# Layer 0 of an edge kernel: gathered rows and products stay in PSUM, and VectorE's finishing step moves between the halves

## Chip, cores and metric

The kernel runs on one core of one Trainium2 chip. The metric is the device time of one execution in microseconds (us); lower is better. Engines: TensorE (PE, with its weight loads PEld), VectorE (DVE), ScalarE (ACT), GpSimd (POOL), and SyncE (SP), whose queue issues most transfers.

## What is computed

Two graph layers over 6250 nodes and 200000 edges, sorted by `dst`. Each layer normalizes the nodes, maps them, forms a product per edge, sums the products by the other end of the edge, and gates the result. For layer 0, per edge (`xs`, `xv` are the mapped rows of node `dst`, 64 scalars and 32 vectors of 3; sums go to node `src`):

```python
rhat = edge_attr / norm(edge_attr);  sh1 = sqrt(3) * rhat
w = relu(edge_feature @ W_fc1) @ W_fc2
w0, w1, w2, w3, w4 = split(w, [64, 128, 160, 192])
xs, xv = s[dst], v[dst]
out0a = w0 * xs
out0b = w3 * dot(xv, sh1) / sqrt(3)
out1a = (w1 * xs)[:, :, None] * sh1[:, None, :]
out1b = w2[:, :, None] * xv
out1c = w4[:, :, None] * cross(xv, sh1) / sqrt(2)
agg = segment_sum(concat(out0a, out0b, out1a, out1b, out1c), src) / 32
```

followed by two matrix products of `agg` (96 to 96, 128 to 32 per component). Layer 1 is of the same kind with the ends exchanged.

## The kernel before

The 200000 edges are 200 groups of 8 tiles of 125 edges. `i` counts pairs of groups and `b` is the group's place in the pair, so the group is n = 2i + b; most buffers exist twice, by `b`. One function, `edge_phase`, serves both layers. Each engine runs its own program, written out by hand, and they meet at semaphores. At run time one of two variants is chosen. With the inputs at hand layer 0 runs `program(True)` (x_window: the rows of x come from 64-row windows of the table, picked by a product with a 0/1 matrix `hot`), and layer 1 runs `windows()`, another path with its own code.

Layer 0, per group:

- SP loads features `ef` (`load_early`), unit vectors `vec` (`load_vectors`), the row numbers `row_of` (`load_rows`), two table windows `xw` (`load_window`, which waits until the products on the older window are done) and behind it the 128 copies of the keys, `keyrow`, with `key` (`load_keys`, for the group before).
- TensorE (L1225 to L1361) works in slots of one group, each of four rounds of two tiles. A round is: `map_pair` of the round before, `turn` (six transposes of the messages), then for the group two ahead one round of `weights_and_x` (L1259), then `sum_pair` (L1301), which adds rows of the same key, for an older group. In the first round of a slot `fc1_of` (L1225) makes the hidden layer in bank 0. `weights_and_x` makes the w (224 columns) of two tiles in one row half of the array, and between them the x (160 columns) of two tiles in the other half (`X_ROUNDS` gives which). w has banks 1 and 2, x bank 7.
- ScalarE copies everything out of PSUM: `hidden` (L1459), `turned_out` (L1491, L1492), `weights` (L1477, two tiles a copy), `x_out` (L1483, into `xg`), `mapped_out` (L1499), `sums_out` (L1511, L1512, into `outs`, after the scatters of two groups before).
- VectorE (L1610 to L1718): `products` waits for all of the group's x and w in SBUF, then makes the messages in two halves of four tiles (`half_products`, 13 instructions each, L1638 to L1653) with `hot_of` (L1606) for the next group between them; then `finish` (L1655: adds vector parts to the mapped rows of two groups before; `sum_pair` waits for it), a copy of the vectors, `slots` (where to scatter) and `same_keys` (L1671: compares keys; needs `keyrow`).
- GpSimd (L1177) only scatters: eight indirect transfers a group that add rows of `outs` to one of four accumulators in memory; each waits for the one four before it.

Half products read w and x from SBUF and keep `y`, `d`, `cross` and `dd` in SBUF. Semaphores `w_ready` (two), `x_ready`, `x_psum`, `turned_psum`, `messages` order them.

## Time and profile before

| | us |
|---|---|
| median of 3 runs | 5731.71 (5726.72 to 5733.42) |
| profiled execution | 5731.62 |
| its span | 5729.8 |

| engine | busy us | share of the span |
|---|---|---|
| PE | 4988.7 | 87% |
| PEld | 4161.2 | 73% |
| DVE | 4230.9 | 74% |
| ACT | 2938.5 | 51% |
| POOL | 4314.5 | 75% |

The page gives one execution's busy time by engine, then by slices of the span. Lines name an instruction's line in the kernel, engine, operation and tiles (output <- inputs). Register and semaphore instructions aren't counted as busy. A matmul of 32-bit numbers stands in the trace as two passes. A time in square brackets at the end of a row is the idle time of that engine just before, and what ended it; "issue" means that the profile shows nothing that was waited for.

### The profile page before, as it was taken

The page shows a single profiled execution, that of the slowest core. Times are in us where ns is not written, and L with a number is a line of the kernel's source. Part 1 is how long each engine was busy: PE and PEld are TensorE (multiplying, and loading weights), DVE is VectorE, ACT ScalarE, POOL GpSimd, SP SyncE. Part 2 cuts the span into 40 slices and gives each one's busy share as a digit, 9 for nine tenths or more (in the row PEclk, how much of TensorE's full clock was granted, in tenths as well). Part 3 has the DMA queues.
Part 4 walks back from the last instruction along what each step waited for, and adds up shares of the span by engine and source line. Part 5 has one row for each costly group of instructions (what it writes and reads, how often), then busy time and mean ns, then how long its engine had stood idle before and what let it go on. Part 6 is the DMA issues. An engine that isn't in the chain of part 4 may idle for free. (4 is left out here: it accounts for less than half of the span.)

```text
span 5729.8 us, 165972 instructions
## 1 busy us (share of the span) xinstructions
PE 4988.7 (87%) x54556; PEld 4161.2 (73%) x54556; DVE 4230.9 (74%) x9948; ACT 2938.5 (51%) x8755; POOL 4314.5 (75%) x3297
## 2 busy tenths in 40 slices
PE   4899999999999999999999983688888888888884
PEld 2688888888888888888888872566666666666663
DVE  6677787777778877777787766577766666776766
ACT  3577777777777777777777754222222222222221
POOL 3388888888888888888888881677777777777773
PEclk8899999999999999999999996899999999999997
DMA  7477777766676766767777665444444444444444
GB/s 246 97 140 119 119 119 119 119 116 117 117 119 119 119 119 117 117 116 119 119 119 119 119 91 186 106 102 101 101 101 101 101 101 101 101 101 101 101 100 141
DMA packets 661358, 671.37 MB, mean 117 GB/s; under 512 B 211354, under 2 KB 595570, under 8 KB 661300
## 3 DMA queue, kind: packets, MB, share of 16 engines
q0 software_dynamic: 312160, 305.25, 35.8%
q1 hardware_dynamic: 349140, 365.45, 22.5%
q8 instruction: 24, 0.39, 0.0%
q14 instruction: 34, 0.28, 0.0%
HBM read 449.05 MB, written 221.31 MB: 117 GB/s over the span
## 5 line engine op out<-in xcount | busy, mean ns | idle before, releaser
L1177 POOL DMA_INDIRECT acc<-e_outs,e_slot x1600 | 2737.8, 1711 | 604.6 <-issue 267.2
L1212 POOL DMA_INDIRECT e_xg<-table,e_idx x1600 | 1529.5, 956 | 665.4 <-issue 513.6
L1234 PE MATMUL psum<-fc,e_hid 64*125 64x224 f32 x3200 | 819.8, 376 | 78.1 <-ACT e_hid L1459 63.9
L1309 PE MATMUL psum<-e_mapped,e_same 125*125 125x194 f32 x3200 | 739.3, 352 | 13.4 <-ACT e_outs L1512 7.1
L1499 ACT ACTIVATE e_mapped<-psum 125x448 f32<-125x448 f32 x800 | 435.4, 544 | 543.6 <-PE psum L1297 543.6
L1575 ACT ACTIVATE e_mapped<-psum 128x480 f32<-128x480 f32 x200 | 114.2, 571 | 1130.2 <-PE psum L1400 1082.7
L1234 PEld LDWEIGHTS psum<-fc,e_hid 64*125 64x125 f32 x3200 | 529.3, 184 | 226.2 <-issue 219.4
L1755 DVE TENSOR_TENSOR e_msg<-e_xg,psum 125x1024 f32<-125x1024 f32 x200 | 244.3, 1221 | 586.1 <-DMA e_xg<-table,e_idx 304.8
L1309 PEld LDWEIGHTS psum<-e_mapped,e_same 125*125 125x125 f32 x3200 | 498.9, 186 | 242.6 <-issue 192.9
L1240 PE MATMUL psum<-e_xw,e_hot 64*125 64x160 f32 x3200 | 649.1, 323 | 0.0
L1283 PE MATMUL psum<-ident,e_msg 125*128 125x125 f32 (+1 forms) x4800 | 646.2, 270 | 0.0
L1638 DVE TENSOR_TENSOR e_msg<-e_wts,e_xg 125x256 f32<-125x256 f32 x400 | 168.5, 421 | 637.5 <-ACT e_xg L1483 637.5
L1383 PE MATMUL psum<-fc,e_hid 64*125 64x256 f32 x3200 | 445.3, 421 | 213.9 <-DVE e_msg L1764 213.9
L1283 PEld LDWEIGHTS psum<-ident,e_msg 125*128 125x128 f32 (+1 forms) x4800 | 548.1, 143 | 103.9 <-issue 103.9
L1294 PE MATMUL psum<-out_s,e_turned 96*125 96x96 f32 x3200 | 612.5, 273 | 1.5 <-ACT e_turned L1492 1.5
L1492 ACT ACTIVATE e_turned<-psum 128x250 f32<-128x250 f32 x1600 | 613.4, 383 | 0.0
L1297 PE MATMUL psum<-map_yz,e_turned 128*125 128x64 f32 x3200 | 611.5, 273 | 0.0
L1295 PE MATMUL psum<-map_q,e_turned 128*125 128x64 f32 x3200 | 568.6, 259 | 0.0
L1477 ACT ACTIVATE e_wts<-psum 125x448 f32<-125x448 f32 x800 | 435.3, 544 | 239.5 <-PE psum L1234 238.8
L1400 PE MATMUL psum<-e_msg,e_same 125*32 125x64 f32 (+2 forms) x22400 | 553.7, 256 | 1.3 <-DVE e_msg L1764 1.3
L1400 PEld LDWEIGHTS psum<-e_msg,e_same 125*32 125x32 f32 x22400 | 493.4, 111 | 81.6 <-issue 66.8
L1383 PEld LDWEIGHTS psum<-fc,e_hid 64*125 64x125 f32 x3200 | 349.6, 202 | 253.8 <-issue 237.8
(191 smaller groups left out, 10160.6 us busy)
## 6 DMA issues: line engine op xcount, KB each, us to landing
e_ef<-in_ef SPq DMA_DIRECT2D x400, 250.0 KB
e_keyrow<-in_src_row SPq DMA_DIRECT2D x200, 500.0 KB
e_row_of<-in_dst_row SPq DMA_DIRECT2D x400, 125.0 KB
nodes_acc<-acc SPq DMA_DIRECT2D x54, 480.0 KB, 5.8
acc<-e_outs,e_slot POOLq DMA_INDIRECT x1600, 3.7
e_xg<-table,e_idx POOLq DMA_INDIRECT x1600
acc<-e_mapped SPq DMA_DIRECT2D x200, 96.0 KB
e_xw<-table SPq DMA_DIRECT2D x400, 40.0 KB
```

Source lines behind the costliest of these rows:

```text
L1177: pool.indirect_dma_start(k.acc[layer][j % ACCS], bass.IndirectOffsetOnAxis(ap=slot[b][:, j:j + 1], axis=0), outs[b][:, j, :], None, compu ...
L1212: pool.indirect_dma_start(xg[b][:, j, :], None, k.table[layer], bass.IndirectOffsetOnAxis(ap=idx_in[b][:, j:j + 1], axis=0)).then_inc(gath ...
L1234: return nc.tensor.matmul(w_ps[q % 2][0:P, j * WCOLS:(j + 1) * WCOLS], hid[b][half:half + 64, cols:cols + P], fc2[half:half + 64, 0:WCOLS] ...
L1240: return nc.tensor.matmul(x_ps[0:P, m * CH:(m + 1) * CH], hot[b][half:half + NEAR, cols:cols + P], xw[b][half:half + NEAR, :], start=True, ...
L1283: ins = nc.tensor.transpose(turned_ps[j][0:size, c * P:(c + 1) * P], msg[b][:, 2 * q + j, lo:lo + size], k.ident[0:P, 0:P])
L1294: nc.tensor.matmul(to[:, 0:96], turned[j][0:96, 0, :], out_s[:, :], start=True, stop=True)
L1295: nc.tensor.matmul(to[:, 96:160], turned[j][:, 1, :], k.map_q[layer][:, :], start=True, stop=True)
L1297: ins = nc.tensor.matmul(to[:, 160:224], turned[j][:, 2, :], k.map_yz[layer][:, :], start=True, stop=True)
L1309: ins = nc.tensor.matmul(sums_ps[0:P, j * SUMS:(j + 1) * SUMS], same[b][:, 2 * q + j, :], row, start=True, stop=True)
L1383: ins = nc.tensor.matmul(all_w_ps[0:P, col:col + SIGNED], hid[b][rows, t * P:(t + 1) * P], fc2[rows, :], start=True, stop=True)
L1400: ins = nc.tensor.matmul(agg_ps[QUARTER * q:QUARTER * (q + 1), to:to + cols], hots[b][:, 2 * q + t, comp, :], msg[b][:, 2 * q + t, of:of + ...
L1492: nc.scalar.activation(turned[j][:, 1:3, :].rearrange("c m e -> c (m e)"), turned_ps[j][:, P:3 * P], ACT.Copy).then_inc(turned_ready, 1)
```

## The change

Only layer 0's edge stage changes in what is executed, and the last step of the unit vectors.

- **x stays in PSUM.** `x_out` is gone. x gets two banks (6 and 7, 256 columns a tile, four tiles); `half_products` reads x there, writes `Y` into the free columns beside it and parts of `D` over the vector part of x, and then signals `x_used`. TensorE's x of the next half waits for `x_used`. The x of a group is now made in the slot before it is used (`nodes_of`, halves in rounds 0 and 2), no longer with w two groups ahead.
- **Two tiles at once.** `weights` makes the w of two tiles, one in each row half, and `nodes_of` the x of two tiles, one in each row half, in rounds 0 and 2, four tiles each. ScalarE copies the w of four tiles in one instruction.
- **A bank shared.** The hidden layer is written into w's first bank, in round 1 of the slot before the one that uses it; features are loaded three groups ahead.
- **VectorE.** `finish` stands between the halves, `hot_of` behind the second. Two of the 13 instructions are merged and one is split; the order within a half changes.
- Tiles of layer 0 are handled in the order 0, 1, 4, 5, 2, 3, 6, 7 (`tile_at`), so the unit vectors are stored in that order, by four instructions a chunk through two buffers.

The core of the diff:

```diff
+def tile_at(layer, place):
+    if layer:
+        return place
+    return 4 * (place // 2 % 2) + 2 * (place // 4) + place % 2
...
-        w_ps, turned_ps, mapped_ps, sums_ps, x_ps = k.banks[1:3], k.banks[3:5], k.banks[5], k.banks[6], k.banks[7]
+        w_ps, turned_ps, mapped_ps, sums_ps, x_ps = k.banks[0:2], k.banks[2:4], k.banks[4], k.banks[5], k.banks[6:8]
+        both_w_ps = k.psum[0:P, 0:2 * BANK].rearrange("p (u c) -> p u c", u=2)
+        all_x_ps = k.psum[0:P, 6 * BANK:8 * BANK].rearrange("p (t c) -> p t c", c=X_COLS)
...
                 def load_window(i, b):
                     if due(i):
-                        sp.wait_ge(x_psum, (i * 2 + (b - 1)) * len(X_ROUNDS))
+                        for half in (0, 1):
+                            sp.wait_ge(x_psum[half], half_of(i, b, 0) - 2)
...
                 def fc1_of(i, b):
+                    last = before(i, b)
                     pe.wait_ge(features[b], (i + 1) * 16)
-                    if due(i) or b:
-                        pe.wait_ge(hid_ready[1 - b], i + b)
-                    nc.tensor.matmul(hid_ps[:, 0:4 * P], fc1[:, :], ef_in[b][:, :], start=True,
+                    if exists(last[0]):
+                        pe.wait_ge(w_ready, half_of(*last, 0) + 1)
+                    nc.tensor.matmul(w_ps[0][:, 0:4 * P], fc1[:, :], ef_in[b][:, :], start=True,
...
+                def weights(i, b, r):
+                    ahead = (i, b) if r == 0 or not inside(*after(i, b)) else after(i, b)
+                    pe.wait_ge(hid_ready[ahead[1]], ahead[0] + 1)
+                    if due(i) or b or r:
+                        pe.wait_ge(w_ready, half_of(i, b, r))
                     for j in (0, 1):
+                        for half in (0, 1):
+                            cols, rows = (2 * r + j) * P, slice(64 * half, 64 * half + 64)
+                            ins = nc.tensor.matmul(w_ps[half][0:P, j * WCOLS:(j + 1) * WCOLS],
+                                                   hid[b][rows, cols:cols + P], fc2[rows, 0:WCOLS],
+                                                   start=True, stop=True)
...
+                def nodes_of(i, b, h):
+                    if h == 0:
                         pe.wait_ge(window_in[b], (i + 1) * 32)
                         pe.wait_ge(hot_ready, i * 2 + (b + 1))
+                    if due(i) or b or h:
+                        pe.wait_ge(x_used, half_of(i, b, h))
+                    for j in (0, 1):
+                        for half in (0, 1):
+                            cols, rows = (2 * h + j) * P, slice(NEAR * half, NEAR * half + NEAR)
+                            ins = nc.tensor.matmul(x_ps[half][0:P, j * X_COLS:j * X_COLS + CH],
+                                                   hot[b][rows, cols:cols + P], xw[b][rows, :],
+                                                   start=True, stop=True)
...
                         turn(i, b, q)
-                        next_weights(q)
+                        if x_window and q % 2 == 0 and inside(*after(i, b)):
+                            nodes_of(*after(i, b), q // 2)
+                        if inside(i + 1, b):
+                            ahead(i + 1, b, q)
...
-                def x_out(i, b, r):
...
                     half_products(i, b, 0)
-                    if x_window and not last:
-                        hot_of(i + 1, b)
-                    half_products(i, b, 1)
+                    if exists(i - 1):
+                        finish(i - 1, b)
+                    half_products(i, b, 1)
+                    if x_window and inside(i + 1, b):
+                        hot_of(i + 1, b)
...
+                    if x_window:
+                        X, Y, D = all_x_ps[:, :, 0:CH], all_x_ps[:, :, CH:X_COLS], all_x_ps[:, :, S_CH:CH]
...
+                    tt(MV[:, :, :, 0:32], V, bc(W[:, :, W_VV:W_SV], 2, 3), ALU.mult)
+                    tt(Y, V, bc(W[:, :, W_CROSS:WCOLS], 2, 3), ALU.mult).then_inc(level, 1)
+                    tt(M[:, :, 0:192].rearrange("p g (h c) -> p g h c", h=2)[:, :, :, 0:S_CH],
+                       bc(X[:, :, 0:S_CH], 2, 2),
+                       W[:, :, 0:192].rearrange("p g (h c) -> p g h c", h=2)[:, :, :, 0:S_CH], ALU.mult)
                     reached(1)
+                    tt(DD, V[:, :, 0, :], bc(e[:, :, 0], 2, V_CH), ALU.mult)
+                    tt(D[:, :, 1:3, :], V[:, :, 1:3, :], bc(e[:, :, 1:3], 3, V_CH), ALU.mult).then_inc(level, 1)
...
+                    tt(DD, DD, D[:, :, 2, :], ALU.add).then_inc(x_used, 1)
+                    dve.wait_ge(x_used, n + 1)
                     tt(M[:, :, 64:96], DD, W[:, :, W_DOT:W_CROSS], ALU.mult).then_inc(messages[b], 1)
```

## Rows read from the trace of the kernel before

**Rows 1.** The page, first part: busy us, share of the span, instructions by engine.
```profile
PE 4988.7 (87%) x54556; PEld 4161.2 (73%) x54556; DVE 4230.9 (74%) x9948; ACT 2938.5 (51%) x8755; POOL 4314.5 (75%) x3297
```

**Rows 2.** By stretch (layer 0, 1): us; PE, PEld, DVE, ACT, POOL busy; clock; DMA; GB/s.
```profile
500.00:1000.00 500.00, 488.73 (x3777) 414.55 (x3776) 397.70 (x1053) 366.63 (x1145) 424.61 (x248) 1.00 0.70 118
4000.00:5000.00 1000.00, 835.09 (x14495) 687.64 (x14496) 698.16 (x1370) 209.44 (x489) 748.24 (x784) 0.96 0.41 101
```

**Rows 3.** Timeline of GpSimd: start us, us, engine, line, operation, tiles [idle before].
```profile
2006.15 1.54 POOL L1177 DMA_INDIRECT acc<-e_outs,e_slot  x1 [0.30 <-issue]
...
2014.07 1.69 POOL L1177 DMA_INDIRECT acc<-e_outs,e_slot  x1 [0.30 <-issue]
...
2018.14 1.89 POOL L1177 DMA_INDIRECT acc<-e_outs,e_slot  x1 [0.30 <-issue]
...
3454.68 1.54 POOL L1177 DMA_INDIRECT acc<-e_outs,e_slot  x1 [0.30 <-DMA acc<-e_outs,e_slot]
```

**Rows 4.** Groups by line, 1500 to 2500 us: busy us, mean ns | idle before.
```profile
L1177 POOL DMA_INDIRECT acc<-e_outs,e_slot x496 | 850.4, 1714 | 151.3 <-issue 84.7 <-DMA acc<-e_outs,e_slot 66.6
```

**Rows 5.** Timeline of VectorE over one group.
```profile
2009.39 0.43 DVE L1638 TENSOR_TENSOR e_msg<-e_wts,e_xg 125x256 f32<-125x256 f32 x1 [3.19 <-ACT e_xg L1483]
...
2013.87 0.47 DVE L1606 TENSOR_SCALAR e_hot<-e_row_of,near_rows 128x500 f32<-128x500 int32 x1
...
2018.07 0.55 DVE L1651 TENSOR_TENSOR e_msg<-e_cross 125x384 f32<-125x384 f32 x1
2018.53 0.28 DVE L1653 TENSOR_TENSOR e_msg<-e_dd,e_wts 125x128 f32<-125x128 f32 x1
2018.74 0.95 DVE L1660 TENSOR_TENSOR e_by_e<-e_mapped,e_kept 125x768 f32<-125x768 f32 x1
...
2021.10 1.20 DVE L1671 TENSOR_TENSOR e_same<-e_keyrow,e_key 125x1000 f32<-125x1000 int32 x1
```

**Rows 6.** Timeline of TensorE: one round, and the stop in the slot's first.
```profile
2003.63 0.45 PE L1234 MATMUL psum<-fc,e_hid 64*125 64x224 f32 x1
...
2004.01 0.30 PE L1240 MATMUL psum<-e_xw,e_hot 64*125 64x160 f32 x1
...
2004.15 0.30 PE L1240 MATMUL psum<-e_xw,e_hot 64*125 64x160 f32 x1
...
2004.58 0.92 PE L1309 MATMUL psum<-e_mapped,e_same 125*125 125x194 f32 x4
2005.34 0.35 PE L1294 MATMUL psum<-out_s,e_turned 96*125 96x96 f32 x2
...
2008.28 0.92 PE L1309 MATMUL psum<-e_mapped,e_same 125*125 125x194 f32 x4
...
2012.33 0.45 PE L1234 MATMUL psum<-fc,e_hid 64*125 64x224 f32 x1 [0.33 <-ACT e_hid L1459]
```

**Rows 7.** Timeline of ScalarE: the last copy of two turned tiles.
```profile
2004.11 0.40 ACT L1492 ACTIVATE e_turned<-psum 128x250 f32<-128x250 f32 x1
```

**Rows 8.** Timeline of SP's queue: a window's and a group's key loads being issued.
```profile
2009.47 1.90 SPq L1059 DMA_DIRECT2D e_xw<-table  x2
2011.57 0.43 SPq L1038 DMA_DIRECT2D e_keyrow<-in_src_row  x1
```

**Rows 9.** Busy time by stretch, as rows 2, while those loads land.
```profile
2012.00:2018.00 6.00, 5.67 (x45) 4.96 (x46) 5.90 (x20) 4.52 (x15) 5.23 (x3) 1.00 0.98 229
```

**Rows 10.** Layer 1's timelines of GpSimd, VectorE, TensorE, and two groups by line.
```profile
4006.76 0.95 POOL L1212 DMA_INDIRECT e_xg<-table,e_idx  x1 [0.31 <-issue]
...
4006.68 0.95 DVE L1758 TENSOR_TENSOR e_msg<-e_xg,psum 125x768 f32<-125x768 f32 x1
...
4000.54 2.00 PE L1383 MATMUL psum<-fc,e_hid 64*125 64x256 f32 x16 [1.10 <-DVE e_msg L1764]
...
L1212 POOL DMA_INDIRECT e_xg<-table,e_idx x784 | 749.9, 957 | 252.1 <-issue 252.1
...
L1663 DVE TENSOR_TENSOR e_mapped<-e_mapped,e_by_e 125x768 f32<-125x768 f32 x62 | 59.4, 958 | 2.1
```

More of the change, by code:

```diff
@@ L52 @@
 SUMS = 2 * 97
-X_ROUNDS = ((4, 5), (6, 7), (0, 1), (2, 3))
+X_COLS = 256
 NEAR = 64
@@ L188, with plus, inside @@
 CHUNKS = 4
+def tile_at(layer, place):
+    if layer:
+        return place
+    return 4 * (place // 2 % 2) + 2 * (place // 4) + place % 2
+def plus(i, b, n):
+    return i + (b + n) // 2, (b + n) % 2
+def inside(i, b):
+    return not isinstance(i, int) or 0 <= 2 * i + b < GROUPS
 class Setup:
@@ L1308, in sum_pair, with ahead, slot @@
                         row = mapped[b][:, 2 * q + j, :].rearrange("p (h c) -> p h c", h=2)[:, :, 0:97]
-                        ins = nc.tensor.matmul(sums_ps[0:P, j * SUMS:(j + 1) * SUMS], same[b][:, 2 * q + j, :],
+                        ins = nc.tensor.matmul(sums_ps[0:P, j * SUMS:(j + 1) * SUMS],
+                                               same[b][:, tile_at(layer, 2 * q) + j, :],
                                                row, start=True, stop=True)
                     ins.then_inc(sums_psum, 1)
-                def pairs(i, b, next_hidden, next_weights):
+                def ahead(i, b, q):
+                    if q % 2 == 0:
+                        weights(i, b, q // 2)
+                    elif q == 1 and inside(*after(i, b)):
+                        fc1_of(*after(i, b))
+                def slot(i, b):
                     one = before(i, b)
@@ L1355, in both @@
                         slot(i, b)
-                loop(pe, 0, LAST, both, peel=2)
+                fc1_of(0, 0)
                 for b in (0, 1):
-                    slot(LAST, b, ahead_too=False)
+                    for q in range(4):
+                        ahead(0, b, q)
+                    if x_window:
+                        nodes_of(0, 0, b)
+                loop(pe, 0, LAST - 1, both, peel=2)
+                both(LAST - 1)
+                both(LAST)
                 map_pair(LAST, 1, 3)
@@ L1555, in both @@
                         slot(i, b)
-                loop(act, 0, LAST, both, peel=2)
+                if layer == 1:
+                    act.wait_ge(e0_in, 16)
+                hidden(0, 0)
                 for b in (0, 1):
-                    slot(LAST, b, ahead_too=False)
+                    for q in range(4):
+                        ahead(0, b, q)
+                loop(act, 0, LAST - 1, both, peel=2)
+                both(LAST - 1)
+                both(LAST)
                 mapped_out(LAST, 1, 3)
@@ L1711, in program @@
                 loop(dve, 0, LAST, both, peel=2)
-                both(LAST, last=True)
+                both(LAST)
                 finish(LAST, 0)
```

264 lines of the change are left out of this document (107 added, 157 removed).

## The prediction

> **What bounds the kernel now.** I read the page's engine shares first, then the busy times by stage, and then, inside the stage that the change touches, each engine's timeline over one group of 1000 edges. The shares alone mislead: TensorE 87%, GpSimd 75%, VectorE 74% [rows 1] are means over layers with different limits. Layer 0's edge stage runs until its last scatter at 3454.68 [rows 3], more than half of the span; in it TensorE is busy 489 of 500 us at a granted clock of 1.00, in layer 1 835 of 1000 at 0.96 [rows 2]. Layer 1's code path (windows) and the node phases hardly change, so the sum is about layer 0 alone.
>
> A group takes 16.13 us there: 496 scatters, eight to a group, fall into 1000 us [rows 4]. Two engines have no room in it. TensorE runs from block to block; its one real stop is 0.33 us for ScalarE's e_hid [rows 6]. GpSimd has no room either, and that is easy to miss, because the page calls it 75% busy: every scatter of L1177 has the same 0.30 us in front of it, also where no other engine runs any more (the last one), so this is the cost of issuing it. 850.4 us busy and 151.3 us before them make up the whole 1000 us [rows 4]. A scatter takes 1.54 us at its shortest and 1.71 in the mean. The reader should lay VectorE's timeline beside it: the scatter of 2006.15 (1.54) has VectorE idle (its 3.19 us wait ends at 2009.39); the one of 2014.07 took 1.69 and L1606 ran until 2014.34; the one of 2018.14 took 1.89 and L1651 ran until 2018.62 [rows 3, 5]. All three fit one rule: 0.12 us after its start the scatter reads its slots, and if VectorE is then in an instruction, it waits for that one's end (0.15 and 0.36 us here). The delays come to 8 x (1.71 - 1.54) = 1.4 us a group, over a floor of 8 x 1.84 = 14.75. In layer 1 a gather of 0.95 us starts at 4006.76 inside L1758 (4006.68 to 4007.63), which reads one operand from PSUM, and takes no longer than the mean of its kind, 957 ns [rows 10]. So instructions with both operands in SBUF delay a scatter, one with a PSUM operand does not.
>
> VectorE works 16.13 - 3.19 = 12.94 us a group and then waits for ScalarE's copy of x [rows 5]. It isn't a bound now.
>
> **TensorE, part by part.** Before, each of four rounds has two w and two x tiles side by side, 0.95 us from the first w to the sums (2003.63 to 2004.58): w sets the length, x lies under it [rows 6]. After, two w tiles run side by side, and two x tiles. An x pass follows the last in 0.14 us (2004.01, 2004.15) [rows 6], so four passes of two tiles cost 0.56 us. That two row halves with equal work run side by side is seen in layer 1: 16 passes of 256 columns in 2.00 us [rows 10]; in single file at x's pace (0.14 us for 160 columns) they would need 3.6. So a half group costs 0.95 + 0.56 = 1.51 instead of 1.90, a group 0.78 less. x and w now stand back to back, which could save one change of tile form a half, up to 0.2 us each: gain 0.78 to 1.2. The first layer's product is issued a slot earlier and in another round, so the 0.33 stop goes. Against it, the fourth round has nothing left between the transposes and the sums, and ScalarE's last e_turned copy ends at 2004.51, 0.88 us after the transposes made way at 2003.63, where the sums give 0.76 of cover (2004.58 to 2005.34) [rows 6, 7]: 0.2 us, 0.1 to 0.4. TensorE alone: 16.13 - 0.78 - 0.33 + 0.2 = 15.2, at best 14.8.
>
> **GpSimd.** Its code is unchanged, but eleven of the thirteen products of a half now have a PSUM operand. Left with two SBUF operands, or with no PSUM operand at all: the subtraction and the last product of each half (L1651 0.55, L1653 0.28), hot 0.47, finish (L1660 0.95, L1663 0.96), same_keys 1.20, and small ones between them (2018.74 plus 1.91 to 2021.10: 0.45 us), together some 6 us a group instead of 12.94 [rows 5, 10]. In proportion the delays fall from 1.4 to 0.65 us. They could fall to 0.2 (scatters slip between), or stay near 1.4, since the longest instructions are those left. 14.75 + 0.65 = 15.4; bounds 14.95 and 16.1. **This is above TensorE's 15.2, so GpSimd sets the pace: 15.4.** A scatter that uses an instruction with PSUM input and PSUM output (Y, D) beside it has no row; by its reads it belongs to the harmless kind. The Trainium skill (SBUF — State Buffer, Who interferes with whom) says that a VectorE instruction with at most one SBUF input keeps off the interface that GpSimd shares; the gather row agrees, and no row here shows it for an output in PSUM.
>
> **VectorE and ScalarE.** Half for half VectorE keeps 13 instructions and the same columns (two products merged, one split), 4.48 us from 2009.39 to the next step at 2013.87 [rows 5]. Operands in PSUM: L1758 (768 columns, one operand in PSUM) takes 0.95 us in layer 1, L1663 (768, both in SBUF) 0.96 [rows 10], so I take no extra; writing into PSUM has no row, between -0.03 and +0.1 us for each of two. Against this stands the Trainium skill (VectorE: DVE Perf Modes, The TRN2 errata): 120 fixed cycles for a PSUM source against 58. By that, 22 instructions a group would cost about 1.4 us more (an estimate from the page), VectorE 14.4 us a group, still under 15.4; 0.95 beside 0.96 speaks against it. ScalarE loses four x copies and turns four w copies into two longer ones; it is busy 367 of 500 us here [rows 2] and off the path. The wait for x (3.19 us) goes, but it covers nothing that counts: late next are the scatters.
>
> x now stays in PSUM in one copy, which adds a ring: the x block of a half waits until VectorE is done with the half before (x_used). Behind that waiting TensorE stand the w products, sums and maps. Half a group is 7.7 us, so after an x block (0.85 with its drain) TensorE has some 6.8 us of other work until the next; VectorE needs 4.1 (4.48 less the last product) to x_used. Hidden, with over 2 us to spare; finish (about 1.9) between the halves fits into the same room, as half plus finish is 6.4 of 7.7.
>
> **Moved in SP's queue.** load_keys stands behind load_window, which waits for the group's x. Before, x was made a slot ahead and VectorE needed the key rows 11.7 us after it began on x (2009.39 to 2021.10 [rows 5]). Now the last x block comes right before the second half, and same_keys wants them about 5 us later (4.48 and hot). The trace: x ends about 2008.15 (2004.45 plus a round of 3.70, sums to sums), SP's first window load starts at 2009.47, the key rows at 2011.57 [rows 6, 8]. They are 500 KB (128 x 1000 words), and from 2012 to 2018 the DMA engines are 0.98 busy at 229 GB/s [rows 8, 9]: landed between 2014.2 (alone) and 2018 (with all that was queued), 6 to 9.9 us after x. I take 7.9, as they are first in their queue. So VectorE stands 2.9 us before same_keys, and the ring is: 7.9, same_keys and away 1.4, a half to x_used 4.1, the x block with its drain 0.85: 14.2 us, bounds 12.4 and 16.2. Under 15.4, hidden; if the scatters gave way, this and TensorE would be next.
>
> Setup: four strided products instead of one per chunk of unit vectors, about 0.2 us each in the first node phase beside other work; loads of features three groups ahead: nothing. Both together 0 to 1 us.
>
> **Sum.** (16.13 - 15.4) x 196 groups = 143 us; the last four groups already drain at the floor (1.54 + 0.30). The profiled execution took 5731.62 us for a span of 5729.8, and the median of the runs is 5731.71, so no correction: 5731.6 - 143 = 5588, rounded to **5587 us**.
>
> **Rivals.**
> - *TensorE decides* (0.14): scatters slip between what is left, 14.8 to 15.1 us, 5470 to 5530. For: instructions shorter than a scatter are few. Against: finish is 1.9 us in one piece, as long as a scatter and its issue, so each group meets it.
> - *The key ring decides* (0.15): 15.7 to 16.1 us, 5650 to 5725, say 5690. For: the DMA engines are at 0.98 just then, and a shorter group packs them more. Against: the keys are first in the queue.
> - *No relief* (0.08): PSUM instructions delay scatters all the same, GpSimd stays at 16.1, 5726. Against: L1758 beside the gather.
> - *Slower* (0.13): the same ring beyond the old period. It decides when the key rows land over 9.8 us after the x block (16.13 - 1.4 - 4.1 - 0.85), or earlier if PSUM costs VectorE time. At the bound of 9.9, and 0.7 us a half for PSUM: 16.9 us, 5731.6 + 0.8 x 196 = 5885.
>
> **How the numbers follow.** My forecast (15.1 to 15.7, 5530 to 5650) has 0.50. Faster: 0.50 + 0.14 + 0.15 = 0.79; same (within 0.2%, about what a measurement of this kernel can tell from no change) 0.08; slower 0.13. The range from 5495 to 5735 leaves out the slower case and the low end of the first rival, some 0.18.
>
> **What would show it.** Right: scatters still with 0.30 us before each and no other wait, mean 1.60 to 1.64; TensorE with short stops of which some end at ScalarE's e_outs or at the sums; no wait of VectorE for ScalarE's x; in its place one before same_keys of 2 to 4 us, ended by the key rows. TensorE's x passes 0.14 apart with two tiles side by side. Wrong: GpSimd waiting for e_slot (then TensorE or a ring decides), TensorE waiting at x for VectorE, scatters still at 1.71, or PSUM products longer than their columns.

## The result and the profile after

The changed kernel takes 5675.8 us (median of 7 runs, 5669.1 to 5704.2) where the kernel before takes 5728.3 beside it (7 runs, 5725.9 to 5733.4): a ratio of 0.9914 (95% interval 0.9900 to 0.9928). The profiled execution took 5669.09 us, its span 5667.2, which is 62.6 us less than before. The forecast had 143 us. So the direction was right, and less than half of the gain came.

Where it came from: the last scatter of layer 0 ends at 3397.63 instead of 3456.22 [rows 3], 58.6 of the 62.6 us; the other 4.0 us come after it. First the page's busy time by engine and two stretches, one in each layer (answering rows 1 and 2: stretch, length, busy us of PE, PEld, DVE, ACT, POOL, granted clock, DMA share, GB/s):

```profile
PE 4826.6 (85%) x54556; PEld 4109.7 (73%) x54556; DVE 4208.5 (74%) x9960; ACT 2574.8 (45%) x7555; POOL 4218.9 (74%) x3297
```

```profile
500.00:1000.00 500.00, 470.33 (x3827) 411.66 (x3826) 398.29 (x1063) 314.55 (x974) 416.65 (x252) 0.99 0.71 121
4000.00:5000.00 1000.00, 828.72 (x14539) 683.69 (x14528) 699.16 (x1373) 210.41 (x492) 748.10 (x785) 0.97 0.41 101
```

Layer 1 is as it was. In layer 0 TensorE now has room: 470 busy of 500 us where it had 489, though more groups pass. VectorE works as long as before. The line of GpSimd's scatters from 1500 to 2500 us (answering rows 4), and scatters of two groups with the very last one (rows 3; start, us, idle before in brackets):

```profile
L1215 POOL DMA_INDIRECT acc<-e_outs,e_slot x507 | 841.9, 1661 | 159.6 <-issue 90.5 <-DMA acc<-e_outs,e_slot 58.8 <-DVE e_slot L1698 10.2
```

```profile
2015.07 1.54 POOL L1215 DMA_INDIRECT acc<-e_outs,e_slot  x1 [0.55 <-DMA acc<-e_outs,e_slot]
...
2018.77 1.90 POOL L1215 DMA_INDIRECT acc<-e_outs,e_slot  x1 [0.31 <-DMA acc<-e_outs,e_slot]
2020.97 2.08 POOL L1215 DMA_INDIRECT acc<-e_outs,e_slot  x1 [0.30 <-issue]
2023.36 1.54 POOL L1215 DMA_INDIRECT acc<-e_outs,e_slot  x1 [0.31 <-issue]
...
3396.09 1.54 POOL L1215 DMA_INDIRECT acc<-e_outs,e_slot  x1 [0.30 <-DMA acc<-e_outs,e_slot]
```

The same stretch of VectorE (rows 5):

```profile
2013.54 1.20 DVE L1685 TENSOR_TENSOR e_same<-e_keyrow,e_key 125x1000 f32<-125x1000 int32 x1 [2.51 <-DMA e_key<-in_src_col]
...
2018.70 0.55 DVE L1663 TENSOR_TENSOR e_msg<-e_cross 125x384 f32<-125x384 f32 x1
...
2020.68 0.96 DVE L1677 TENSOR_TENSOR e_mapped<-e_mapped,e_by_e 125x768 f32<-125x768 f32 x1
...
2023.38 0.42 DVE L1655 TENSOR_TENSOR psum<-psum,e_vec 125x256 f32<-125x256 f32 x1
```

A group is eight scatters, so it takes 8 x (841.9 + 159.6) / 507 = 15.80 us. Laid side by side, the two timelines show the rule of the prediction at work: the scatter of 2018.77 reads its slots 0.12 us later, inside L1663, which ends at 2019.25: 0.36 late (1.90 for 1.54). The scatter of 2020.97 meets L1677, which ends at 2021.64: 0.55 late (2.08). The one of 2023.36 meets L1655, which reads PSUM and writes PSUM, and is not late at all: the row that the prediction lacked.

Three rows could be chance, so here are the 1513 scatters from 300 to 3300 us of the changed kernel, sorted by what VectorE is doing 0.12 us after the scatter's start. Beside nothing, 253 scatters take 1.54 us in the mean, and none is over 0.03 us late. Beside instructions with an operand in PSUM, 634 scatters take 1.54, and one is late; 191 of them stand beside one that reads and writes PSUM. Beside instructions without any operand in PSUM, 592 scatters take 1.83 in the mean, and 489 are late. (The other 34 stand beside one of each kind.) In the kernel before, where no product touches PSUM, 1113 of the 1114 scatters beside an instruction are late, and none of the other 371.

The mean scatter of 1.661 is 0.12 over the shortest, 0.96 us a group, where the forecast had 0.65; and one gap in some is 0.55 instead of 0.30, 0.08 us a group (159.6 / 507 against 151.3 / 496).

TensorE's timeline (rows 6): the new block of x and w, and the two kinds of stop that are left:

```profile
2004.41 0.81 PE L1297 MATMUL psum<-e_xw,e_hot 64*125 64x160 f32 x8
2005.05 0.92 PE L1281 MATMUL psum<-fc,e_hid 64*125 64x224 f32 x8
2005.90 0.92 PE L1337 MATMUL psum<-e_mapped,e_same 125*125 125x194 f32 x4
...
2013.87 0.92 PE L1337 MATMUL psum<-e_mapped,e_same 125*125 125x194 f32 x4 [0.63 <-ACT e_outs L1530]
2015.16 0.46 PE L1322 MATMUL psum<-out_s,e_turned 96*125 96x96 f32 x2 [0.37 <-ACT e_turned L1510]
```

The block takes 2005.90 - 2004.41 = 1.49 us (forecast 1.51). The waits from 1500 to 2500 us (total, times, longest):

```profile
DVE e_same L1685 <- DMA e_key<-in_src_col: 136.1, 63, 3.6
ACT e_mass L1529 <- DMA acc<-e_outs,e_slot: 130.7, 55, 4.9
DVE e_msg L1648 <- PE psum L1297: 31.0, 23, 3.3
PE psum L1322 <- ACT e_turned L1510: 23.8, 90, 0.5
PE psum L1337 <- ACT e_outs L1530: 17.9, 22, 1.8
PE psum L1297 <- DVE e_dd L1665: 1.7, 4, 0.5
```

VectorE's wait for ScalarE's x is gone, and one for the key rows stands in its place, as forecast. The second row was not forecast: ScalarE's copy of the sums waits for scatters that have not landed. TensorE's wait for its x space (last row) is nothing.

### The profile page after: what moved, and what is told of

The parts are those of the page before. It is cut to its first block and busy times, and to the rows that moved or that the text cites. A ratio compares the mean times of both kernels' runs of the same rounds, so it can differ in the third digit from the quotient of the medians.

```text
span 5667.2 us, 164404 instructions
## 1 busy us (share of the span) xinstructions
PE 4826.6 (85%) x54556; PEld 4109.7 (73%) x54556; DVE 4208.5 (74%) x9960; ACT 2574.8 (45%) x7555; POOL 4218.9 (74%) x3297
## 5 line engine op out<-in xcount | busy, mean ns | idle before, releaser
L1215 POOL DMA_INDIRECT acc<-e_outs,e_slot x1600 | 2645.0, 1653 | 637.0 <-issue 291.0
L1337 PE MATMUL psum<-e_mapped,e_same 125*125 125x194 f32 x3200 | 706.8, 343 | 102.4 <-ACT e_outs L1530 64.2
L1337 PEld LDWEIGHTS psum<-e_mapped,e_same 125*125 125x125 f32 x3200 | 522.3, 189 | 320.1 <-issue 191.7
L1322 PE MATMUL psum<-out_s,e_turned 96*125 96x96 f32 x3200 | 642.2, 282 | 70.0 <-ACT e_turned L1510 69.2
L1322 PEld LDWEIGHTS psum<-out_s,e_turned 96*125 96x125 f32 x3200 | 507.0, 188 | 155.5 <-ACT e_turned L1510 154.2
L1685 DVE TENSOR_TENSOR e_same<-e_keyrow,e_key 125x1000 f32<-125x1000 int32 x200 | 240.5, 1203 | 426.3 <-DMA e_key<-in_src_col 426.3
L1402 PEld LDWEIGHTS psum<-fc,e_hid 64*125 64x125 f32 x3200 | 346.1, 200 | 254.7 <-issue 240.1
L1492 ACT ACTIVATE e_wts<-psum 125x896 f32<-125x896 f32 x400 | 369.9, 925 | 295.1 <-PE psum L1281 294.8
L1325 PEld LDWEIGHTS psum<-map_yz,e_turned 128*125 128x125 f32 x3200 | 480.2, 190 | 0.0
L1323 PEld LDWEIGHTS psum<-map_q,e_turned 128*125 128x125 f32 x3200 | 480.1, 189 | 0.0
```

Source lines behind the costliest of these rows:

```text
L1215: pool.indirect_dma_start(k.acc[layer][j % ACCS], bass.IndirectOffsetOnAxis(ap=slot[b][:, j:j + 1], axis=0), outs[b][:, j, :], None, compu ...
L1322: nc.tensor.matmul(to[:, 0:96], turned[j][0:96, 0, :], out_s[:, :], start=True, stop=True)
L1323: nc.tensor.matmul(to[:, 96:160], turned[j][:, 1, :], k.map_q[layer][:, :], start=True, stop=True)
L1325: ins = nc.tensor.matmul(to[:, 160:224], turned[j][:, 2, :], k.map_yz[layer][:, :], start=True, stop=True)
L1337: ins = nc.tensor.matmul(sums_ps[0:P, j * SUMS:(j + 1) * SUMS], same[b][:, tile_at(layer, 2 * q) + j, :], row, start=True, stop=True)
L1402: ins = nc.tensor.matmul(all_w_ps[0:P, col:col + SIGNED], hid[b][rows, t * P:(t + 1) * P], fc2[rows, :], start=True, stop=True)
```

## The experiments

**Theory (pace).** In the changed kernel GpSimd sets the pace, and its scatters are held up by VectorE's instructions with operands in SBUF only; the miss is the size of that. **Rivals.** The ring through the key rows (x, products, the compare of keys that waits for them, the next x) holds it; the order of scatters against sums holds it (ScalarE's new wait); TensorE holds it. In the table the group's time is 8 x (busy + idle) / count of the scatter's row from 1500 to 2500 us, "held up" is 8 x (mean - 1.541), "more idle" is what the idle time has over 0.305 a scatter. All three are of this stretch of the profiled execution; the median time is of all runs.

| kernel | median us | ratio to before (95%) | group us | held up | more idle |
|---|---|---|---|---|---|
| before | 5728 to 5740 | | 16.16 | 1.38 | 0.00 |
| changed | 5676 | 0.9914 (0.9900 to 0.9928) | 15.80 | 0.96 | 0.08 |
| e1 scatter order | 5657 | 0.9866 (0.9849 to 0.9882) | 15.75 | 0.98 | 0.00 |
| e2 keys first | 5699 | 0.9933 (0.9916 to 0.9949) | 16.02 | 0.62 | 0.62 |
| e3 order and keys | 5622 | 0.9810 (0.9793 to 0.9826) | 15.61 | 0.78 | 0.05 |
| e5 cut | 5611 | 0.9793 (0.9777 to 0.9809) | 15.50 | 0.43 | 0.30 |
| e12 order and cut | 5590 | 0.9770 (0.9748 to 0.9792) | 15.34 | 0.38 | 0.19 |
| e6 order, keys, cut | 5569 | 0.9721 (0.9705 to 0.9737) | 15.37 | 0.35 | 0.25 |
| e8 x copied to SBUF | 5831 | 1.0179 (1.0162 to 1.0196) | 16.52 | 1.65 | 0.10 |
| e7 finish behind both halves | 7243 | 1.2642 (1.2621 to 1.2663) | 23.90 | 0.32 | 8.81 |

### What TensorE alone would take: half the scatter, in both kernels

```diff
                     pool.indirect_dma_start(k.acc[layer][j % ACCS],
-                                            bass.IndirectOffsetOnAxis(ap=slot[b][:, j:j + 1], axis=0),
-                                            outs[b][:, j, :], None, compute_op=ALU.add).then_inc(added[b][j], 16)
+                                            bass.IndirectOffsetOnAxis(ap=slot[b][0:64, j:j + 1], axis=0),
+                                            outs[b][0:64, j, :], None, compute_op=ALU.add).then_inc(added[b][j], 16)
```

In the changed kernel (e4), expected:

> The changed kernel scattering only rows 0 to 63 of each tile of 125 (layer 0), so the upper rows' sums are left out; a scatter should be clearly shorter than 1.54 us. It shows what is next when GpSimd and its transfers are cheap. Theory Pace and theory Ring: the period falls to TensorE's own, 14.8 to 15.2 us, the time to 5480 to 5560. Theory Keys: ScalarE's wait for landed scatters goes, but the period stays over 15.4, the time over 5590.

Measured: 5494.4 us, ratio 0.9584 (0.9565 to 0.9603). Its scatters, and TensorE's wait that is left, 1500 to 2500 us:

```profile
L1215 POOL DMA_INDIRECT acc<-e_outs,e_slot x535 | 810.9, 1516 | 190.3 <-issue 144.7 <-DMA acc<-e_outs,e_slot 25.3 <-DVE e_slot L1698 20.4
```

```profile
PE psum L1322 <- ACT e_turned L1510: 12.6, 66, 0.2
```

A group takes 8 x 1001.2 / 535 = 14.97 us, inside the 14.8 to 15.2 that the prediction gave TensorE, and the stop that it priced at 0.2 us a group is 12.6 / 67 = 0.19. GpSimd now has idle time, so it isn't the bound here. TensorE isn't what holds the changed kernel at 15.80; the scatters are. Half the rows are half the traffic of the scatters too, so this run alone doesn't part GpSimd from the DMA engines; e5 below does, with all the traffic in less time (DMA share of the stretch 0.73, in the changed kernel 0.71).

In the kernel before (e9, the same lines), expected:

> The kernel before, with each scatter moving only the 64 lower rows of its tile (the sums of the upper rows are left out). It shows what was next behind GpSimd in the kernel before. The changed kernel fell from 15.83 to 14.97 us a group by the same edit. By the rows of before TensorE is busy 489 of 500 us with one stop of 0.33 us a group, so it is next at 15.8 us or a little under: 5650 to 5720. If GpSimd alone held the kernel before and TensorE had room, this would fall like the changed kernel, to 5570 or less, and pairing the tiles on TensorE would have been worth nothing.

Measured: 5734.6 us, ratio 0.9990 (0.9980 to 0.9999). Its scatters, the waits of VectorE for x and of TensorE for e_hid, and the busy times of the stretch (columns as in rows 2):

```profile
L1177 POOL DMA_INDIRECT acc<-e_outs,e_slot x496 | 738.6, 1489 | 262.8 <-DVE e_slot L1684 127.1 <-issue 117.4 <-DMA acc<-e_outs,e_slot 18.3
```

```profile
DVE e_msg L1638 <- ACT e_xg L1483: 192.2, 62, 3.2
PE psum L1234 <- ACT e_hid L1459: 22.5, 62, 0.4
```

```profile
1500.00:2500.00 1000.00, 977.52 (x7553) 829.27 (x7551) 794.94 (x2106) 733.95 (x2294) 737.47 (x496) 1.00 0.50 94
```

Scatters 0.22 us shorter, GpSimd idle for 112 us more, and still 496 scatters in the stretch [rows 4]. TensorE is busy 977.5 of 1000 us, as in the kernel before (977.5), and its one stop, for e_hid, takes the other 22.5: it has no time left. So GpSimd did not set the pace of the kernel before: TensorE's 16.13, stop included, did, and I was wrong to expect a fall at all. GpSimd had no idle time because its delays filled the period: 14.77 of work and 1.38 of delay. From 300 to 3300 us they fall at the same six VectorE instructions in every group (L1606, L1639, L1642, L1645, L1651, L1663). A busy engine whose instructions can stretch is not thereby the bound. The prediction's "no room" and "the delays come to 1.4 us" looked at one number from two sides, and that number was set by another engine.

### The long instructions of VectorE, cut up

```diff
-                    tt(same[b][:, :, :], keyrow[b][0:P, :, :], bc(keys_c, 2, P), ALU.is_equal)
+                    for t in range(0, G, 2):
+                        tt(same[b][:, t:t + 2, :], keyrow[b][0:P, t:t + 2, :], bc(keys_c[:, t:t + 2], 2, P),
+                           ALU.is_equal)
...
-                    tt(vectors, vectors, by_e[:, :, :, :], ALU.add).then_inc(finished, 1)
+                    for h in (slice(0, 4), slice(4, 8)):
+                        ins = tt(vectors[:, h], vectors[:, h], by_e[:, h, :, :], ALU.add)
+                    ins.then_inc(finished, 1)
```

The first instruction of `finish` is cut in the same way. In the changed kernel (e5), expected:

> The changed kernel, with VectorE's longest instructions cut up: the compare of keys in four pieces of two tiles, the two of finish in two pieces of four tiles each. The same columns, eight instructions for three (so VectorE works some 0.3 us longer a group). If a scatter waits for the end of the VectorE instruction that is under way when it reads its slots (and GpSimd sets the pace), shorter pieces delay it less: the mean scatter falls from 1.66 us to about 1.60, and the time by about 8 x 0.05 x 196 = 80 us, to 5590 to 5630. If the keys, ScalarE's wait for the scatters of two groups before or TensorE hold the changed kernel, the scatters get shorter but GpSimd waits longer between them, and the time stays within 15 us of the changed kernel's 5676. If two SBUF operands cost a scatter by VectorE's busy time and not by instruction, scatters stay at 1.66 and the time too.

Measured: 5610.7 us. Its scatters, and the compare of keys:

```profile
L1215 POOL DMA_INDIRECT acc<-e_outs,e_slot x518 | 826.3, 1595 | 177.1 <-issue 100.2 <-DMA acc<-e_outs,e_slot 59.8 <-DVE e_slot L1703 17.1
L1689 DVE TENSOR_TENSOR e_same<-e_keyrow,e_key 125x250 f32<-125x250 int32 x260 | 91.8, 415 | 139.4 <-DMA e_key<-in_src_col 139.4
```

VectorE does the same columns in more instructions and the scatters are held up 0.43 us a group instead of 0.96. The wait for the key rows is as long as ever (139.4). So it is the length of an instruction that a scatter pays for, not how much VectorE works, and pace holds. Of the 0.53 us saved, 0.22 come back as idle time of GpSimd, which now waits for others.

In the kernel before (e10), expected:

> The kernel before, with VectorE's compare of keys cut into four pieces and finish's two instructions into two each (what gave the changed kernel some 65 us). In before the scatters stand at a fixed place against VectorE's work, and only 0.22 of the 1.38 us of delay a group comes from one of these three; the other products, with both operands in SBUF, would delay the scatters as before, and TensorE is close behind at 15.8: 5690 to 5735. If those three long instructions were what made GpSimd slow from the start, 5650 or less, and x in PSUM would not have been needed.

Measured: 5761.0 us, ratio 1.0042 (1.0026 to 1.0059): no gain, a small loss where I had none.

```profile
L1177 POOL DMA_INDIRECT acc<-e_outs,e_slot x492 | 850.3, 1728 | 150.0 <-issue 85.0 <-DMA acc<-e_outs,e_slot 65.0
```

```profile
L1309 PE MATMUL psum<-e_mapped,e_same 125*125 125x194 f32 x982 | 226.3, 352 | 4.9
```

The scatters are held up a little more than before (1.728), still without idle time. The loss is TensorE's: it now stops ahead of the sums (L1309, 4.9 us in 61 stops, in the kernel before none), which wait for VectorE's `finish`. Cut up, `finish` ends 11.42 us after VectorE began on x instead of 11.29, and a group takes 0.11 us more. GpSimd's delays again fill the period (1.50 us for 1.38). So the cut gains nothing where TensorE sets the pace.

### x copied to SBUF again

```diff
+                def x_out(i, b, h):
+                    if due(i):
+                        act.wait_ge(messages[b], i * 2)
+                    for u in (0, 1):
+                        act.wait_ge(x_psum[u], half_of(i, b, h) + 1)
+                    nc.scalar.activation(xg[b][0:P, 4 * h:4 * h + 4, :], all_x_ps[:, :, 0:CH],
+                                         ACT.Copy).then_inc(x_ready, 1)
...
-                    if x_window:
-                        X, Y, D = all_x_ps[:, :, 0:CH], all_x_ps[:, :, CH:X_COLS], all_x_ps[:, :, S_CH:CH]
```

`x_out` runs behind `turned_out` in rounds 0 and 2; TensorE and VectorE wait for `x_ready`. Expected:

> The changed kernel with x copied to SBUF again by ScalarE (two copies of four tiles a group), VectorE reading it there and keeping Y and D in SBUF; the pairing on TensorE, the shared bank and finish between the halves stay. It parts the two gains of the change. If TensorE's pairing made the gain, it stays: 5660 to 5690. If x in PSUM made it, because VectorE's products no longer delay scatters: the scatters go back to 1.69 to 1.71 us, GpSimd to 16.0 us or more a group, and the time to 5700 to 5740 at least, more if ScalarE's copies come late.

Measured: 5830.8 us, above what I expected and slower than the kernel before.

```profile
L1216 POOL DMA_INDIRECT acc<-e_outs,e_slot x485 | 847.2, 1747 | 154.1 <-issue 98.1 <-DMA acc<-e_outs,e_slot 51.1 <-DVE e_slot L1708 4.9
```

With all products in SBUF a scatter takes 1.747 us and GpSimd hardly idles: 16.52 us a group, more than in before. That GpSimd is the bound here, and doesn't only look busy, is seen behind it: ScalarE's copies of the sums wait 196.2 us in 1000 for scatters that have not landed, and TensorE's sums 38.6 us for ScalarE. The rest of the change without x in PSUM costs 100 us; x in PSUM gives 155 us on top of it (5831 to 5676). So the gain is not TensorE's pairing alone. What x in PSUM would give without the pairing, no run shows.

### finish between the halves

In the changed kernel, undone (e7):

```diff
                     half_products(i, b, 0)
-                    if exists(i - 1):
-                        finish(i - 1, b)
                     half_products(i, b, 1)
+                    if exists(i - 1):
+                        finish(i - 1, b)
```

> The changed kernel with one part undone: VectorE's finish behind both halves of the products, as before. It moves, it gets no shorter, so if GpSimd sets the pace by the instructions that delay its scatters, nothing changes: 1.65 to 1.67 us a scatter, within 25 us of 5676. If the place of finish matters (TensorE's sums wait for it, and the x of the next half is asked for before), TensorE's waits for VectorE's finish grow by up to 4 us a group, and the time goes up to 5720 or more.

Measured: 7243.3 us. Neither theory had a number near it; the second had the mechanism, with half the price (up to 4 us a group, where it is 8.1). TensorE and VectorE over one group:

```profile
2006.83 0.92 PE L1337 MATMUL psum<-e_mapped,e_same 125*125 125x194 f32 x4
...
2012.99 0.81 PE L1297 MATMUL psum<-e_xw,e_hot 64*125 64x160 f32 x8
...
2020.28 1.66 PE L1337 MATMUL psum<-e_mapped,e_same 125*125 125x194 f32 x4 [5.72 <-DVE e_mapped L1677]
...
2029.20 0.81 PE L1297 MATMUL psum<-e_xw,e_hot 64*125 64x160 f32 x8
```

```profile
2013.97 0.56 DVE L1648 TENSOR_TENSOR e_msg<-psum,e_wts 125x384 f32<-125x384 f32 x1 [3.26 <-PE psum L1297]
...
2019.26 0.96 DVE L1677 TENSOR_TENSOR e_mapped<-e_mapped,e_by_e 125x768 f32<-125x768 f32 x1
...
2030.19 0.56 DVE L1648 TENSOR_TENSOR e_msg<-psum,e_wts 125x384 f32<-125x384 f32 x1 [7.72 <-PE psum L1297]
```

It is a ring: the second half's x (2012.99), its products, finish (to 2020.2), the sums that wait for it (2020.28), and behind them in TensorE's order the next x (2029.20), for which VectorE waits 7.7 us. With finish between the halves the sums are released before the second x is needed, and the ring is open. The stop has a second price. The stretches before the stop, of the stop, behind it, and later (the column before the DMA share is the granted clock):

```profile
2005.00:2014.00 9.00, 9.00 (x78) 7.94 (x78) 4.39 (x14) 6.51 (x21) 6.45 (x5) 1.00 0.53 52
2014.50:2020.20 5.70, 0.05 (x2) 0.00 (x0) 5.63 (x16) 0.92 (x1) 0.00 (x0) 0.77 0.37 117
2020.30:2027.60 7.30, 7.30 (x31) 7.30 (x32) 2.10 (x6) 2.76 (x9) 4.51 (x3) 0.50 0.46 84
2028.00:2037.50 9.50, 9.50 (x82) 8.43 (x83) 4.36 (x13) 6.49 (x21) 8.07 (x5) 1.00 0.51 52
```

After 5.7 us without work TensorE runs at a granted clock of 0.50, the lower of its two levels (1.2 GHz), for 7.3 us with no gap in its work, and four sums that took 0.92 us at 2006.83 take 1.66. As an estimate, half of 7.3, some 3.6 of the 8 us that a group loses, is clock.

The same move alone in the kernel before (e11):

```diff
                     half_products(i, b, 0)
+                    if exists(i - 1):
+                        finish(i - 1, b)
+                    half_products(i, b, 1)
                     if x_window and not last:
                         hot_of(i + 1, b)
-                    half_products(i, b, 1)
```

> The kernel before, with one part of the change alone: VectorE's finish between the halves of the products, the 0/1 matrix behind them. In before x is made two groups ahead, so TensorE's sums never wait for finish while VectorE waits for x, and the place of finish should not matter: within 30 us of 5730. In the changed kernel, undoing this part cost 1567 us, since there x is asked for only after the half before it. If finish's place is worth something by itself (the sums of the older group can start sooner), it is faster by 1% or more.

Measured: 5725.7 us, ratio 0.9978 (0.9968 to 0.9987). A gain of 0.2%: there the place hardly matters, as expected of a kernel that makes x two groups ahead.

### The order of the scatters and the place of the key loads

The change makes the sums in the order 0, 1, 4, 5, 2, 3, 6, 7, but GpSimd still scatters 0 to 7. ScalarE's second copy of sums, of tiles 4 and 5, must find them scattered for the group two before, and that is the sixth scatter instead of the fourth. e1 scatters in the order of the sums:

```diff
+                    t = tile_at(layer, j)
                     pool.indirect_dma_start(k.acc[layer][j % ACCS],
-                                            bass.IndirectOffsetOnAxis(ap=slot[b][:, j:j + 1], axis=0),
-                                            outs[b][:, j, :], None, compute_op=ALU.add).then_inc(added[b][j], 16)
+                                            bass.IndirectOffsetOnAxis(ap=slot[b][:, t:t + 1], axis=0),
+                                            outs[b][:, t, :], None, compute_op=ALU.add).then_inc(added[b][t], 16)
```

The waits for the scatter four before are renamed alike. Expected:

> The changed kernel with one edit: GpSimd scatters the tiles of a group in the order in which their sums are made (0, 1, 4, 5, 2, 3, 6, 7), accumulators by place in that order. In the changed kernel ScalarE's second copy of sums in a group waits for the fifth and sixth scatter of two groups before, where the kernel before waited for the third and fourth, and it stands there 130.7 us in 1000 (55 waits). Theory Ring (that order closes a ring ScalarE sums - slots - six scatters - landing, two groups long): the 130.7 us go to under 30, the period falls from 15.8 to 15.2 to 15.5 us, the time to 5560 to 5620. Theory Pace (GpSimd's own delays set 15.8 us, whatever the order): the wait moves, the period stays within 0.1, the time 5655 to 5690.

Measured: 5657.0 us, some 19 less than the changed kernel.

```profile
L1216 POOL DMA_INDIRECT acc<-e_outs,e_slot x509 | 846.6, 1663 | 155.2 <-DMA acc<-e_outs,e_slot 79.3 <-issue 73.2 <-DVE e_slot L1699 2.7
```

```profile
ACT e_mass L1530 <- DMA acc<-e_outs,e_slot: 158.8, 110, 4.8
```

In this stretch GpSimd's extra idle time is gone, and the scatters are as long as ever: 15.75 is GpSimd's issue, work and delays, and nothing else. Over the whole layer its idle time falls from 637.0 to 606.3 us. ScalarE's wait stays, as it should behind an engine that sets the pace.

e2 loads the key rows ahead of the window:

```diff
                         load_vectors(i, b)
+                        if exists(before(i, b)[0]):
+                            load_keys(i, b)
                         if x_window and inside(i + 1, b):
                             load_rows(i + 1, b)
                             load_window(i + 1, b)
-                        if exists(before(i, b)[0]):
-                            load_keys(i, b)
```

> The changed kernel with one edit: SP issues the key rows before the row numbers and the table windows, so they don't stand behind the wait for the group's x. VectorE's wait before same_keys (136.1 us in 1000, 2.16 a group) should go in either case. Theory Ring or Pace: VectorE has room, the period moves by under 0.15 us, the time stays 5645 to 5690. Theory Keys (the late keys push VectorE's second half and slots back, and so everything): the period falls to 15.2 to 15.5, the time to 5560 to 5620.

Measured: 5699.0 us, slower than the changed kernel and outside the range of either theory. From 1500 to 2500 us, and TensorE's waits from 300 to 3300:

```profile
DVE e_msg L1648 <- PE psum L1297: 196.8, 123, 8.0
```

```profile
PE psum L1337 <- ACT e_outs L1530: 89.7, 41, 3.1
```

The wait for the key rows is gone, and a wait for x takes its place: the key rows did not hold the kernel. What grows with it is TensorE's stops at ScalarE's sums, 2.2 us each in the mean (in the changed kernel the same wait is 50.4 us in 59 stops); TensorE's granted clock in the layer is 0.97 to 0.98 instead of 0.99 to 1.00. That these two are the whole cost is not shown.

e3 has both edits. Expected:

> Both edits together: scatters in the order of the sums, and key rows ahead of the windows. Theory Ring: as the order alone, with at most 20 us more, 5540 to 5620. Theory Keys: as the keys alone. Theory Pace: 5640 to 5690, GpSimd without a gap other than 0.30 us at a mean scatter of 1.65 us.

Measured: 5622.5 us, better than either, 2.5 us above the range of theory Ring and below that of Pace. TensorE's same wait, 300 to 3300 us:

```profile
PE psum L1338 <- ACT e_outs L1531: 30.2, 47, 2.1
```

So keys first pays only once the scatters run in the order of the sums: then TensorE's stops at ScalarE shrink from 89.7 to 30.2 us. The scatters are also held up less than with the order alone (0.78 for 0.98 us a group); why, no run parts.

### All of it

e6 joins order, keys and cut:

> The changed kernel with three edits: scatters in the order in which the sums are copied out, key rows loaded ahead of the window's rows, and VectorE's three longest instructions cut up. With the first two alone it took 5622, 15.63 us a group, 0.74 us of delay by VectorE among them. GpSimd sets the pace: the delays halve, 15.25 to 15.35 us a group, 5555 to 5575. TensorE is next, and it can't go under 14.97 (with scatters of half the rows), so not under about 5490. If something else held the kernel with the two edits, no better than 5610.

Measured: 5568.7 us (5565.9 to 5574.2), as expected; the fastest of the kernels that do the whole work, 2.8% below the kernel before.

```profile
L1216 POOL DMA_INDIRECT acc<-e_outs,e_slot x522 | 827.3, 1585 | 175.3 <-DMA acc<-e_outs,e_slot 84.5 <-issue 83.7 <-DVE e_slot L1704 7.0
```

e12 is the same with the key rows loaded last:

> The changed kernel with the scatters in the order of the sums and VectorE's three longest instructions cut up, but the key rows loaded last, as the change has them. With all three edits it took 5569, with the cut alone 5611, with the keys' place alone 5699 (the changed kernel itself 5676). It tells what the place of the key loads is worth once the scatters are cheap. If the ring through the key rows is hidden, as forecast at 14.2 us a group, 5560 to 5585, with VectorE's wait for the key rows still some 130 us in 1000. If VectorE's wait for the key rows has become the bound, 5595 or more, no better than the cut alone.

Measured: 5589.6 us, between the two expectations, with one run at 5612.5. VectorE's wait for the key rows is as long as before:

```profile
DVE e_same L1690 <- DMA e_key<-in_src_col: 130.5, 66, 3.9
```

In the stretch of the table the two are alike (15.34 and 15.37), but over the layer e6 is ahead: its last scatter ends at 3296.33, that of e12 at 3311.16. The place of the key loads is then worth some 20 us, not the bound but no longer free.

## Why the prediction was right and wrong

**TensorE: right.** The block of x and w takes 1.49 us, and TensorE 14.97 us a group once the scatters are cheap (e4), with 0.19 for the fourth round. The x space (x_used) costs nothing (1.7 us in 1000). That one change of tile form less saves up to 0.2 us a half, as the prediction allowed, no run shows: the block took 1.49 where 1.51 was forecast without it.

**The rule for the scatters: right.** Every delay read above ends with an instruction that has its operands in SBUF alone, and the count of all scatters bears it out. The part without a row, an output in PSUM, belongs to the harmless kind, as the Trainium skill (SBUF — State Buffer, Who interferes with whom) has it for an instruction with at most one SBUF input outside the 2-port modes; the scatter of 2023.36 agrees, and so do the 191 beside an instruction that reads and writes PSUM, 1.56 us at most. `hot_of`, with one tile and one number a row as inputs, does delay scatters in both kernels (1.69 [rows 3, 5]); whether it ran in such a mode, no run shows.

**The size of the delays: the step that failed.** "In proportion the delays fall from 1.4 to 0.65 us": they fell to 0.96 in the stretch, to 0.90 over the whole layer (8 x (1.653 - 1.541)). Two things are wrong in it. It goes by VectorE's busy time, while a scatter that meets an instruction waits for its rest: a long one is met more often and costs more each time. What was left in SBUF, the compare (1.20) and finish (0.95, 0.96), was the longest. As an estimate, with a scatter falling anywhere, the delay goes with the sum of the squares: 1.20, 0.96, 0.95, twice 0.55, 0.55 and twice 0.29 give 4.34, times 8 / (2 x 15.8) is 1.10 us a group. That is nearer to 0.96 than 0.65 is, if too high; e5 moved the delays by length alone. The trace says the same: from 300 to 3300 us the scatters are 174 us late in all, and 67 of it is spent waiting for the end of the compare, 71 for that of finish. And the starting point, 1.4, was no price at all: it was the slack of GpSimd under TensorE's period (e9, e10), so it says nothing of what VectorE's instructions would cost at another period.

**The waits of GpSimd: the term that was put at nothing.** The prediction took the tile order as a matter of the unit vectors alone. It also parts the order of the sums from that of the scatters. In the stretch shown GpSimd idles 0.08 us a group more, over the whole layer 0.2 (below), and e1 gains 19 us.

Together, by the stretch: 0.96 - 0.65 + 0.08 = 0.39 us a group, 77 us over 196 groups; 5587 + 77 = 5664, and the profiled execution took 5669. That it comes so close is in part luck, because the stretch has fewer waits than the rest of the layer and the gain in the setup (below) is not in the sum. All 1600 scatters, before and after, from the two pages:

```profile
L1177 POOL DMA_INDIRECT acc<-e_outs,e_slot x1600 | 2737.8, 1711 | 604.6 <-issue 267.2
L1215 POOL DMA_INDIRECT acc<-e_outs,e_slot x1600 | 2645.0, 1653 | 637.0 <-issue 291.0
```

The scatters took 92.8 us less. Without the wait ahead of the first one (114.93 and 107.37) GpSimd idled 39.9 us more. The first scatter starts 5.7 us earlier. 92.8 - 39.9 + 5.7 = 58.6 us, which is all that the layer gained. So of the 84 us that are missing from the forecast's 143, the size of the delays has 50 and the waits 40, and the setup gives 6 back.

That the pace is GpSimd's and the next bound TensorE's, e4 and e5 bear out; the rival "TensorE decides" did not happen, nor "no relief".

**What bound the kernel before: half right.** The prediction named two engines without room. For TensorE it is so: e9 shows that TensorE set 16.13. For GpSimd it was read from a line without idle time, and it had 1.38 us of delay to give. As a starting point 16.13 did no harm, since both stood there; the 1.4 that was scaled did.

**VectorE in PSUM: right.** 384 columns with a PSUM operand and a PSUM output, beside the same product in SBUF in the kernel before (1500 to 2500 us):

```profile
L1649 DVE TENSOR_TENSOR psum<-psum,e_wts 125x384 f32<-125x384 f32 x126 | 70.1, 556 | 0.0
```

```profile
L1640 DVE TENSOR_TENSOR e_y<-e_xg,e_wts 125x384 f32<-125x384 f32 x124 | 68.4, 552 | 0.0
```

4 ns, so the larger fixed cost that the Trainium skill (VectorE: DVE Perf Modes, The TRN2 errata) gives for a PSUM source doesn't show here.

**The key rows: right, with an edge.** The wait is 136.1 / 63 = 2.2 us (forecast 2.9), and hidden in the changed kernel (without it, in e2, the time does not fall); once the scatters run in order it costs some 20 us (e12 beside e6).

**finish: half right.** "Fits into the same room" holds. But the step took its place for a matter of room; it opens a ring that would cost 1567 us.

**Setup: a small gain, not a small loss.** The first scatter starts at 223.03 instead of 228.72; which part of the change brings that, no run parts:

```profile
228.72 1.66 POOL L1177 DMA_INDIRECT acc<-e_outs,e_slot  x1 [114.93 <-DVE e_slot L1684]
```

```profile
223.03 1.66 POOL L1215 DMA_INDIRECT acc<-e_outs,e_slot  x1 [107.37 <-DVE e_slot L1698]
```

## What to carry to other kernels

An engine without idle time is the bound only if its instructions can't stretch: make them cheaper and see whether the period moves. Where one engine's transfers wait for another's instruction in flight, cut the longest instructions rather than the sum of them. And when the order of tiles changes, follow every consumer and every buffer that is freed in that order.

## What the hardware showed that I had not expected

A scatter of 64 rows takes 1.41 us at its shortest where one of all rows takes 1.54, and the 0.30 us before it stay: half the rows save 8% of it. From e9:

```profile
2008.66 1.41 POOL L1177 DMA_INDIRECT acc<-e_outs,e_slot  x1 [0.31 <-issue]
```

The stop of TensorE shown in e7 cost its 5.7 us and then 7.3 us at a granted clock of 0.50, while the changed kernel, with stops like the 0.37 and 0.63 us shown above, has 0.99 from 500 to 1000 us.

In e8 the rule for the scatters has an exception: 273 of 1439 scatters (300 to 3300 us) waited beyond the instruction under way. The one of 2003.09 takes 2.18 us, until L1675 is done at 2003.85, though L1673, under way when it reads its slots, is done at 2003.65. Why those two instructions count as one there, no run parts.
